# Column strips of 32 for every matmul, and an f32 LSTM recurrence, in a fused LSTM and GRU kernel

### What is the reference?

```python
# LSTM, 32 steps; h0 = cond, c0 = 0
a = x_t @ Wx + b + prev_h @ Wh             # Wx, Wh: 128 x 512
i, f, o = sigmoid(a[:, :128]), sigmoid(a[:, 128:256]), sigmoid(a[:, 256:384])
g = tanh(a[:, 384:])
next_c = f * prev_c + i * g
next_h = o * tanh(next_c)
x = x + hs
# GRU, 32 steps; h0 = 0; vz, vr, vh come from cond and the biases
z = sigmoid(x_t @ W_z + h @ U_z + vz)
r = sigmoid(x_t @ W_r + h @ U_r + vr)
hh = tanh(x_t @ W + (r * h) @ U + vh)
h_new = (1 - z) * h + z * hh
x = x + hs
```

### What was edited?

`mm`, and a new `mm_first` for products that open a group, now issue one product as four: columns 32 c to 32 c + 32 of the stationary operand, into the same 32 partitions of PSUM, all with the whole moving operand. The fillers, the transposes and the openings of banks go through them too. The recurrence multiplies the scaled f32 weights `Wh_s` by `H`, one product per gate. The bf16 and f16 parts and the instructions that made them are gone, and PE waits for `h_ready` in place of `h_hi_ready` and `h_lo_ready`.

```diff
+    STRIP = 32
-        Wh_part = sb("Wh_part", [P, 3, NG * P], BF16)
-        Wh_left = sb("Wh_left", [P, NG * P])
+        Wh_s = sb("Wh_s", [P, NG * P])
-        H_part = sb("H_part", [P, 2, 2, N], F16)
...
@@ vector @@
-                nc.vector.tensor_scalar(Wh_part[:, 0, c:e], Wh_raw[:, c:e], scale, None, ALU.mult).then_inc(wh_step, 1)
...
+                nc.vector.tensor_scalar(Wh_s[:, c:e], Wh_raw[:, c:e], scale, None, ALU.mult).then_inc(wh_ready, 1)
...
                     dve.wait_ge(th_ready, t + 1)
-                    stt(H_part[:, b_, 0, :], gates[:, b_, 2 * N:3 * N], 1.0, th[:, b_, :],
-                        ALU.add, ALU.mult).then_inc(h_hi_ready, 1)
                     stt(H[:, hc:hc + N], gates[:, b_, 2 * N:3 * N], 1.0, th[:, b_, :],
                         ALU.add, ALU.mult).then_inc(h_ready, 1)
...
-                if t < T - 1:
-
-                    dve.wait_ge(h_ready, t + 1)
-                    nc.vector.tensor_tensor(H_part[:, b_, 1, :], H[:, hc:hc + N], H_part[:, b_, 0, :],
-                                            ALU.subtract).then_inc(h_lo_ready, 1)
@@ tensor @@
             def mm(out_, lhsT, rhs):
 
-                return nc.tensor.matmul(out_, lhsT, rhs, start=False, stop=False, skip_group_check=True)
+                for c in range(0, P, STRIP):
+                    last = nc.tensor.matmul(out_[c:c + STRIP], lhsT[:, c:c + STRIP], rhs, start=False, stop=False,
+                                            skip_group_check=True)
+                return last
+
+            def mm_first(out_, lhsT, rhs, stop=True):
+
+                for c in range(0, P, STRIP):
+                    last = nc.tensor.matmul(out_[c:c + STRIP], lhsT[:, c:c + STRIP], rhs, start=True, stop=stop,
+                                            skip_group_check=True)
+                return last
...
-                return nc.tensor.matmul(bank_[:, 0:cols], busy[:, :].to_broadcast([P, P]),
-                                        busy[:, :].to_broadcast([P, cols]),
-                                        start=True, stop=True, skip_group_check=True)
+                return mm_first(bank_[:, 0:cols], busy[:, :].to_broadcast([P, P]), busy[:, :].to_broadcast([P, cols]))
...
-            def recurrent(t, g, part, hpart):
-
-                return mm(gate_cols(t // TG, g)[:, t % TG, :], Wh_part[:, part, g * P:(g + 1) * P],
-                          H_part[:, (t - 1) % 2, hpart, :])
+            def recurrent(t, g):
+
+                hc = (t - 1) % TG * N
+                return mm(gate_cols(t // TG, g)[:, t % TG, :], Wh_s[:, g * P:(g + 1) * P], H[:, hc:hc + N])
...
-                    pe.wait_ge(h_hi_ready, t)
+                    pe.wait_ge(h_ready, t)
                     for gate in range(NG):
-                        for part in range(3):
-                            recurrent(t, gate, part, 0)
-                    pe.wait_ge(h_lo_ready, t)
-                    for gate in range(NG):
-                        for part in range(2):
-                            last = recurrent(t, gate, part, 1)
+                        last = recurrent(t, gate)
                     last.then_inc(lstm_pre, 1)
```

More of the change, by code:

```diff
@@ L6 @@
 BF16 = mybir.dt.bfloat16
-F16 = mybir.dt.float16
 ALU = mybir.AluOpType
@@ L133, in lstm_then_gru_residual @@
         wx_ready = sem("wx_ready")
-        wh_step = sem("wh_step")
-        wh_left_ready = sem("wh_left_ready")
         wh_ready = sem("wh_ready")
@@ L144, in lstm_then_gru_residual @@
         c_ready = sem("c_ready")
-        h_hi_ready = sem("h_hi_ready")
         h_ready = sem("h_ready")
-        h_lo_ready = sem("h_lo_ready")
         g_ready = sem("g_ready")
@@ L236, in _ @@
                                         ALU.mult).then_inc(b_ready, 1)
-            pool.wait_ge(wh_step, 4)
-            nc.gpsimd.tensor_tensor(Wh_part[:, 2, 2 * P:], Wh_left[:, 2 * P:], Wh_part[:, 1, 2 * P:],
-                                    ALU.subtract).then_inc(wh_ready, 1)
             def slot(t):
@@ L294, in x2_copy @@
                 nc.scalar.mul(X2[:, a * P:e * P], xT_ps[i][:, 0:(e - a) * P], 2.0).then_inc(x2_ready, 1)
[L297 to L300, removed]
             def slot(t):
@@ L472, in x_transpose @@
                 for q in range(a, e):
-                    last = nc.tensor.transpose(xT_ps[i][:, (q - a) * P:(q - a + 1) * P], x_rows[:, q, :], ident[:, :])
+                    last = mm_first(xT_ps[i][:, (q - a) * P:(q - a + 1) * P], x_rows[:, q, :], ident[:, :])
                 last.then_inc(xT_ready, 1)
@@ L510, in _ @@
             pe.wait_ge(cond_in, 16)
-            nc.tensor.transpose(cond_ps[:, 0:N], cond_rows[:, :], ident[0:N, 0:N]).then_inc(condT_ps_ready, 1)
+            mm_first(cond_ps[:, 0:N], cond_rows[:, :], ident[0:N, 0:N]).then_inc(condT_ps_ready, 1)
             pe.wait_ge(first_seeded, NG)
@@ L536, in slot @@
                     if t == 1:
-                        pe.wait_ge(wh_step, 4)
                         pe.wait_ge(wh_ready, 2)
-                    pe.wait_ge(h_hi_ready, t)
+                    pe.wait_ge(h_ready, t)
                     for gate in range(NG):
-                        for part in range(3):
-                            recurrent(t, gate, part, 0)
-                    pe.wait_ge(h_lo_ready, t)
-                    for gate in range(NG):
-                        for part in range(2):
-                            last = recurrent(t, gate, part, 1)
+                        last = recurrent(t, gate)
                     last.then_inc(lstm_pre, 1)
@@ L553, in slot @@
                     for j in range(3):
-                        last = nc.tensor.matmul(cond_ps[:, V_COLS + j * N:V_COLS + (j + 1) * N], gC[:, j, :], condT[:, :],
-                                                start=(j == 0), stop=True, skip_group_check=True)
+                        last = (mm_first if j == 0 else mm)(cond_ps[:, V_COLS + j * N:V_COLS + (j + 1) * N], gC[:, j, :],
+                                                            condT[:, :])
                     last.then_inc(v_ps_ready, 1)
@@ L628, in y_x1 @@
                     pe.wait_ge(y_rows_ready, q)
-                nc.tensor.matmul(y_ps[:, 0:P], X1[:, :], ident[:, :], start=True, stop=False,
-                                 skip_group_check=True).then_inc(yx_done, 1)
+                mm_first(y_ps[:, 0:P], X1[:, :], ident[:, :], stop=False).then_inc(yx_done, 1)
             def y_g(q):
```

### What does the profiler show before the change?

How to read it: one execution, slowest core, us unless ns; L and a number is a source line. 1 busy time by engine, 2 the same in 40 slices (tenths; PEclk the granted TensorE clock), 3 DMA queues, 4 the chain that set the end, 5 groups by cost and what they waited for, 6 DMA issues and landing times.

```text
span 85.7 us, 2842 instructions
## 1 busy us (share of the span) xinstructions
PE 79.8 (93%) x1072; PEld 73.7 (86%) x1074; DVE 54.6 (64%) x315; ACT 44.3 (52%) x209; POOL 10.6 (12%) x30
## 2 busy tenths in 40 slices
PE   5798999999999999999999999999999998999930
PEld 2157989999999999999999999999999998977510
DVE  0432477477777877777787778777777787764330
ACT  1530465467566646664666466646664646462300
POOL 5960301010101010101010101010101010100000
PEclk9999999999999999999999999999999999999998
DMA  0899400000000000000001000100010001000101
GB/s 0 217 268 185 105 0 0 8 0 4 0 11 0 10 21 8 0 25 6 8 0 31 11 0 0 31 8 0 0 31 8 4 0 38 0 0 5 30 0 31
DMA packets 4417, 2.36 MB, mean 28 GB/s; under 512 B 1252, under 2 KB 4100, under 8 KB 4404
## 3 DMA queue, kind: packets, MB, share of 16 engines
q1 hardware_dynamic: 3732, 1.97, 10.0%
q0 software_dynamic: 96, 0.20, 0.8%
q10 hardware_dynamic: 576, 0.02, 0.4%
HBM read 1.66 MB, written 0.52 MB: 25 GB/s over the span
## 4 chain that ended last, share of the span: by engine, by line
PE 83%; DMA 7%; DVE 3%; SPq 1%; ACT 1%; issue 1%
PE lstm_ps L466 29%; PE rh_ps L466 27%; PE z_ps L466 12%; DMA Wh_raw<-in_L_cond_Wh_dram 7%; PE idle_ps L490 6%; PE y_ps L466 3%; PE y_ps L629 2%; PE z_ps L473 2%; PE y_ps L554 1%; SPq L204 1%; ACT hh L323 1%; DVE G L353 1%; DVE Pz L353 1%; SPq L205 0%; DVE RH L353 0%
## 5 line engine op out<-in xcount | busy, mean ns | idle before, releaser
L466 PE MATMUL lstm_ps<-H_part,Wh_part 128*128 128x32 f16 x620 | 20.5, 177 | 0.0
L466 PEld LDWEIGHTS lstm_ps<-H_part,Wh_part 128*128 128x128 bf16 x620 | 19.7, 96 | 0.5 <-issue 0.3
L490 PE MATMUL idle_ps<-busy 128*128 128x320 bf16 (+1 forms) x45 | 15.2, 368 | 0.0
L466 PE MATMUL rh_ps<-X,gW 128*128 128x64 f32 x64 | 13.9, 300 | 0.1
L353 DVE SCALAR_TENSOR_TENSOR vu<-gates 128x64 f32<-128x64 f32 x32 | 7.3, 228 | 9.6 <-ACT gates L307 9.0
L256 POOL TENSOR_TENSOR X<-X,H 128x64 f32<-128x64 f32 x16 | 5.2, 327 | 61.6 <-PE rh_ps L466 35.0
L307 ACT ACTIVATE gates<-lstm_ps 128x128 f32<-128x128 f32 x32 | 8.9, 277 | 7.2 <-PE lstm_ps L466 5.5
L466 PE MATMUL rh_ps<-G,gU 128*128 128x32 f32 x62 | 12.1, 277 | 0.2
L466 PE MATMUL z_ps<-G,gU 128*128 128x32 f32 x62 | 11.6, 269 | 0.0
L323 ACT ACTIVATE hh<-rh_ps 128x32 f32<-128x32 f32 x32 | 6.3, 197 | 10.1 <-PE rh_ps L466 10.1
L466 PE MATMUL lstm_ps<-X,Wx_s 128*128 128x128 f32 x56 | 11.4, 308 | 0.0
(11 more groups left out here) (74 smaller groups left out, 113.8 us busy)
## 6 DMA issues: line engine op xcount, KB each, us to landing
out_dram<-y_rows SPq DMA_DIRECT2D x8, 64.0 KB
x_rows<-in_x_dram SPq DMA_DIRECT2D x4, 112.0 KB, 4.6
Wx_raw<-in_L_cond_Wx_dram SPq DMA_DIRECT2D x1, 256.0 KB, 3.2
Wh_raw<-in_L_cond_Wh_dram SPq DMA_DIRECT2D x1, 256.0 KB, 5.9
x_rows<-in_x_dram SPq DMA_DIRECT2D x1, 64.0 KB
gU_raw<-in_L_cond_U_r_dram POOLq DMA_DIRECT2D x1, 64.0 KB, 3.6
gU_raw<-in_L_cond_U_z_dram POOLq DMA_DIRECT2D x1, 64.0 KB, 4.0
gU_raw<-in_L_cond_U_dram POOLq DMA_DIRECT2D x1, 64.0 KB, 4.7
```

The lines of the kernel that those rows point to most:

```text
L466: return nc.tensor.matmul(out_, lhsT, rhs, start=False, stop=False, skip_group_check=True)
L490: return nc.tensor.matmul(bank_[:, 0:cols], busy[:, :].to_broadcast([P, P]), busy[:, :].to_broadcast([P, cols]), start=True, stop=True, sk ...
```

### How fast was the old version?

| | |
|---|---|
| median of 3 runs | 87.07 us (86.85 to 87.84) |
| span of the profiled execution | 85.7 us |
| PE busy | 79.8 us, 93%, 1072 matmuls |
| PEld (weight loads) busy | 73.7 us, 86%, 1074 |
| DVE busy | 54.6 us, 64% |
| ACT busy | 44.3 us, 52% |
| chain that ended last | PE 83%, DMA 7%, DVE 3% |
| mean granted TensorE clock | 0.996 |

### What did the forecast say?

The prediction took the LSTM loop and PE's queue to fill each 2.07 us step. Recurrence 0.49 plus rest 1.34 made 1.83 us; 31 steps saved 7.4 of 87.07, about 79.6 us, likeliest 79.5, range 75 to 92.

### Faster or slower?

New time over old: 1.088, so slower.

The changed kernel took 95.44 us (median of 4, 94.44 to 96.06), the kernel before 87.45 us (median of 4): a ratio of 1.088, 95% interval 1.078 to 1.098. It is slower. The ratio leaves out the execution of 96.06 us, a slower one over 1.5% above the fastest.

A forecast was written before the change was run, and what follows sets the result against it.

The forecast's parts named there:

- Strips that overlap make an f32 product cheap: TensorE's f32 products: four strips whose loads and products overlap cost an estimated 0.08 us, in place of about 0.20.
- the four of a step's recurrence: LSTM recurrence: 4 x 0.08 plus 0.17 us by which its end outlasts its issue, 0.49 us in place of 0.66.
- A step of 1.83 us in place of 2.07: LSTM loop: recurrence of 0.49 us plus 1.34 us for the rest, a step 0.24 us shorter.
- The sum: Whole kernel: 31 shorter steps take 7.4 us from 87.07, leaving about 79.6 us.
- the six or so other products of a step: PE's queue: some six other f32 products a step, with the queue then taking 0.3 + 0.5 + 0.1 us.
- stops binding: PE's queue, busy throughout 36 to 52 us before, would no longer limit the 1.83 us step.
- The way named to the other side: Recurrence: strips run one after another, 0.80 us instead of 0.49, so about 97 us; slower was given 0.26.

### Why was the prediction wrong?

**The main cause.** The kernel got slower, 95.44 us for 87.45, because TensorE ran out of instructions. Four strips per product, each a weight load and a matmul, raised PE's records from 2146 to 5688. They run out in blocks of about 256, and from one block to the next it took 3.5 to 4.4 us, 3.76 on average. Between 20 and 92 us PE (TensorE's matmuls) stood still 17 times for 14.6 us in all, in places where no semaphore held it, and each time it went on 1.2 to 1.5 us after a 16 KB packet of the instruction queue had landed. With strips of 64 in place of 32, so half the instructions for the same products, the stops were gone and the kernel took 85.03 us. That the wait is for that block is inferred from this timing and from the counts; what passes between a packet's landing and PE's going on is not shown.

**Strips that overlap make an f32 product cheap: right.** The prediction estimated 0.08 us for a striped f32 product in place of 0.20, and 0.49 us for the four of a step's recurrence. The trace has 0.46 us for them, where the twenty 16-bit products took 0.66 and four whole f32 products at 0.20 us would take 0.80. The Trainium skill, "TensorEngine Tiling (Array Packing)", Key Properties, states that different tiles load and multiply in parallel; the trace agrees, with 32 matmuls and 32 weight loads, of 201 and 114 ns on average, within 0.46 us.

**A step of 1.83 us in place of 2.07: right only between stops.** Steps that no stop held up took 1.84 us several times (others 1.87 to 1.96). Over the 29 steps from the third to the last that would give back 3 to 7 us. With the stops the mean of these steps was 2.41 us.

**The sum: this is the step that failed.** The prediction took 31 steps of 1.83 us to "about 79.6 us", put the six or so other products of a step at 0.3 + 0.5 + 0.1 = 0.9 us of PE's queue, and said that this queue "stops binding". It priced the strips by the time of the array and not by the number of instructions, though their fourfold number was plain in the diff. A step has about 170 matmuls and weight loads, and at 3.7 us for 256 they need about 2.5 us, more than the 1.83 of the loop: so PE's queue went on binding. The missing term is 14.6 us of stops, against 3 to 7 us gained in the steps: 8 to 11 us net. Measured from the third H (the LSTM's state) to the last, 29 steps took 69.97 us (15.70 to 85.67) in place of 60.00 (16.60 to 76.60), 10.0 us more; the start and the end were 1.5 us shorter together, and the profiled spans differ by 94.2 - 85.7 = 8.5 us.

It could have been seen ahead in part. The page before shows 8 packets of instructions of 16 KB (0.13 MB) in 85.7 us, and 500 records in 16 us. The time that a block needs, however, was in no row of the kernel before, where 256 instructions lasted 8.2 us and PE never ran dry.

**The way named to the other side: the right sign, the wrong reason.** The prediction held 97 us possible if strips ran one after another. The time came within 2 us of that, but the strips do overlap.

**It isn't the clock.** In the kernel whose strips were applied to the old recurrence (139.97 us), eight blocks of 256 took 30.32 us at a granted clock of 0.50 and 28.62 us at 0.96, 6% apart. The changed kernel has its stops in stretches with a clock of 1.00. Its granted clock was below that in others (0.50 from 10 to 13 us, 0.78 from 61.4 to 68.7), but it reached its third H 0.9 us sooner than the kernel before, and in the second of these stretches 512 records took 7.24 us, 3.62 for 256, no longer than elsewhere.

**It isn't the array's work.** When the fillers (the products of zeros) were issued as one strip in place of four, 282 instructions went whose products ran beside their neighbours' and that nobody waits for, and 3.1 us went with them (92.33 us). 282 / 256 x 3.7 us is 4.1 us, and 2.6 us for the 180 that stood neither in the first 12 us nor after the last stop.

**The two halves don't add up.** Strips with the old recurrence alone took 139.97 us (one execution), since 20 products a step became 80. The f32 recurrence alone took 157.92 us. In its trace a step took 2.42 us while the granted clock was at 1.00, and 4.37 once it sat at 0.50, from 19 us on; what put it there is open. Together they took 95.44 us, since the one product per gate keeps the instructions of the strips down, and the strips keep the f32 product short.

The Trainium skill, "Runtime: NRT & Kernel Launch", Instruction fetch mechanics, states that instructions come in blocks of 16 KiB, 256 instructions, fetched over a DMA queue of the sequencer's own while the block before runs, and that crossing a boundary is mostly hidden. The trace agrees on the blocks (22 packets, 0.36 MB; 255 to 258 records from stop to stop). On the hiding it agrees where 256 instructions lasted 8.2 us (the kernel before) and 6.1 us (strips of 64), and disagrees in the changed kernel, which ran 256 in 2.8 us (49.51 to 52.32) and then stood still.

### What carries over to other kernels?

Before a product is split into smaller ones that overlap, count the instructions of the step: weight loads and matmuls, and two of each for an f32 product. In these runs TensorE got 256 per 3.5 to 4.4 us where it ran dry, some 3.7 on average, about 14.5 ns each (3.7 us / 256); a step of 2.01 us with 85 of them (676 / 16 us x 2.01 us, strips of 64) is supplied; twice as many, 170 (strips of 32), need 170 x 14.5 ns = 2.5 us where the step between stops takes 1.84 us, and it starves. Then try the wider strip (here 64 was better than 32), and don't strip what only fills time. In the profile the sign is idle time of PE put down to issue in the middle of a group, at equal counts of instructions.

### What did the runs show that was not expected?

- Half the split is the better one: strips of 64 have a slower recurrence (0.66 us for 0.46) and a faster kernel (85.03 us for 95.44).
- A block of instructions takes nearly as long at half the clock as at the full one (3.79 us on average at 0.50 against 3.58 at 0.96), so this limit doesn't scale with TensorE's granted clock.
- In the changed kernel the packet of instructions itself took 0.9 to 1.4 us of the 3.76 us between blocks, and had landed 1.2 to 1.5 us before PE went on. The next one began 1.0 to 1.7 us after that.
- Whole f32 products in place of 20 short 16-bit ones took the kernel to 157.92 us, with a granted clock of 0.50 in the profiled execution, though PE had been fully busy in the kernel before too, at 1.00. Two other executions were as long with a recorded mean clock near 1.0. Neither is explained, though at the clock of 1.00 the steps of the profiled one took 2.42 us and not 4.37.
